# LSTM on one core: the bias row issued first, its spread ahead of the zero products, the third chunk of x behind Wh

## The chip, the cores and the metric

One core of a Trainium2 chip runs the kernel. The metric is the device time of one execution in microseconds. It is given as the median of several executions, and lower is better. One further execution was profiled, and every row below comes from it.

## What is computed

The reference is an LSTM over 128 time steps with a batch of 32 and a width of 512, whose output is added to its input. In its essence:

```python
xW = einsum('ntd,dg->ntg', x, Wx) + b        # x (32,128,512), Wx (512,2048)
def step((h, c), xw_t):
    a = xw_t + h @ Wh                        # Wh (512,2048)
    i, f, o = sigmoid(a[:, :H]), sigmoid(a[:, H:2*H]), sigmoid(a[:, 2*H:3*H])
    g = tanh(a[:, 3*H:])
    c = f * c + i * g
    h = o * tanh(c)
    return (h, c), h
out = x + all h                              # h starts as cond_1024, c as zero
```

All tensors are float32. x and the output are 8.4 MB each, Wx and Wh 4.2 MB each.

## The kernel before

**Tiling.** The 512 units are cut into four blocks j of 128. Each block sits on 32 partitions (the batch), so a tile of 128 partitions by 512 columns in PSUM holds all four gates of one time step for the whole batch. Four matmuls with 32 columns of stationary operand, one for each j, go side by side through TensorE; a "group" of four is meant where this document counts. The contraction over 512 is cut into four parts m.

**Number formats.** In the steady loop every float32 operand is split into two float16 parts (hi and lo), and three products of parts stand for one float32 product. The parts of Wx and Wh have to be made first. Until they are there, the kernel uses the float32 weights directly: `x_full` for the input products of steps 0 to 3, and `h_full_product` for the recurrent products of steps 0 to 7.

**Staging of x.** x comes in chunks of four time steps. A chunk is four DMAs of 64 KB (one for each j) into one of the two buffers of `x_raw`; VectorE transposes it (`x_turned` counts these). A second copy of each chunk goes to `x_res` ("residual"), again four DMAs, because x is added to h at the end of a step.

**The start, engine by engine.** ScalarE issues two of the four DMAs of x's first chunk, then the one of the bias row (L363 to L366), loads its table, and waits for `bias_spread`. It then copies the bias from bank PB into the four banks of steps 0 to 3 (L372, `seeded`). SyncE issues, in this order: the other half of x's first chunk, rows m = 0 and 1 of Wx, x's second chunk, row 2, the initial h (`h0_in`), row 3, rows 0 to 2 of Wh, and the last row of Wh in two halves (L232 to L246). After that it waits for `x_turned` 1 and issues x's third chunk (L247, L248), waits for `x_turned` 2 and issues the fourth, then the residuals of the first and second chunk (L251, L252). TensorE opens the four banks with a product of zeros, opens bank PB + 1, makes WARM_OPEN = 5 groups of zero products, spreads the bias row over the partitions by four products with a column of ones (L762), makes WARM_FIRST = 8 more groups of zeros, and then waits for the banks to be seeded. What follows on TensorE is in order: `x_full` for each m as row m of Wx lands, `h_full_product` for rows 0 to 2 of Wh, three groups of zeros, the two halves of the last row of Wh (L683), ten groups of zeros, and the recurrent product of step 1.

**The first steps on VectorE.** The order is written out by hand. In step 0 VectorE makes c and h, and turns h for TensorE (`hT_full`). It then waits for the whole residual of the first chunk (L587), adds h to it (`out_buf`, L589), and after that makes the last three pieces of the lo part of Wx (`first_jobs(0)`, L509, L423). Then step 1 begins with `fc` (L545). TensorE's input product of step 4, made in step 1 (`first_product`) needs all eight lo pieces.

Of the kernel before, what the change touches and what calls it, by code (L numbers as in the profile page):

```python
# [16 lines left out]
PB = 4  # L17
# [1 line left out]
PIECE = 2  # L19
RAW = BODY  # L20
PARTS = 2
WARM_OPEN = 5
WARM_FIRST = 8
WARM_START = 3
MAX_SEED_EXP = 60
WH_SHARE = 1536
# [12 lines left out]
def lstm_kernel(nc: bass.Bass, x: bass.AP, h0: bass.AP, wx: bass.AP, wh: bass.AP, bias: bass.AP,  # L39
# [18 lines left out]
    bias_rows = bias.rearrange("(p n) -> p n", p=1)  # L58

    ctx = ExitStack()  # L60
    with ctx:
        def sb(name, shape, dt):
            return ctx.enter_context(nc.sbuf_tensor(name, shape, dt))

        def sem(name):
            return ctx.enter_context(nc.semaphore(name))
# [5 lines left out]
        bias_row = sb("bias_row", [1, G * H], F32)  # L72
# [51 lines left out]
        wh_last = [sem(f"wh_last{e}") for e in range(2)]  # L124
        h0_loaded = sem("h0_loaded")
        bias_loaded = sem("bias_loaded")
# [78 lines left out]
        @block.sync  # L205
        def _(sp):
            def load_x(i, k):
                for j in range(J):
                    sp.dma_start(x_raw[Q * j:Q * j + Q, k % 2, :, :],  # L209
                                 x_units[chunk_of(i, k), j, :, :, :]).then_inc(x_raw_loaded[k % 2], 16)  # L210

            def load_residual(i, k):
                for j in range(J):
                    sp.dma_start(x_res[Q * j:Q * j + Q, k % 2, :, :],
                                 x_units[chunk_of(i, k), j, :, :, :]).then_inc(x_res_loaded[k % 2], 16)

            def chunk_dmas(i, k):
                if has_chunk(i, k + 4):
                    sp.wait_ge(x_turned, chunk_of(i, k) + 3)
                    load_x(i, k + 4)  # L220
                ends = known(i) and chunk_of(i, k) == NCH - 1
                for a, b in ((0, CH - 1), (CH - 1, CH)) if ends else ((0, CH),):
                    sp.wait_ge(out_ready, CH * chunk_of(i, k) + b)
                    for j in range(J // 2 if ends and b == CH else J):
                        sp.dma_start(out_units[chunk_of(i, k), j, :, a:b, :],
                                     out_buf[Q * j:Q * j + Q, k % 2, a:b, :]).then_inc(out_stored[k % 2], 16)
                if has_chunk(i, k + 2):
                    load_residual(i, k + 2)

            for n in range(2):  # L230
                sp.sem_inc(out_stored[n], OUT_FREE)
            for j in range(J // 2):  # L232
                sp.dma_start(x_raw[Q * j:Q * j + Q, 0, :, :], x_units[0, j, :, :, :])\
                  .then_inc(x_raw_loaded[0], 16)
            for m in range(M):
                sp.dma_start(wx_raw[:, m, :], wx_rows[m, :, :]).then_inc(wx_in[m], 16)  # L236
                if m == 1:
                    load_x(0, 1)
                if m == 2:
                    for j in range(J):  # L240
                        sp.dma_start(h0_in[Q * j:Q * j + Q, :], h0_rows[j, :, :]).then_inc(h0_loaded, 16)  # L241
            for m in range(M - 1):
                sp.dma_start(wh_raw[:, m, :], wh_rows[m, :, :]).then_inc(wh_in[m], 16)  # L243
            for e in range(2):
                sp.dma_start(wh_raw[:, M - 1, HALF * e:HALF * e + HALF],
                             wh_rows[M - 1, :, HALF * e:HALF * e + HALF]).then_inc(wh_last[e], 16)  # L246
            sp.wait_ge(x_turned, 1)  # L247
            load_x(0, 2)  # L248
            sp.wait_ge(x_turned, 2)
            load_x(0, 3)  # L250
            load_residual(0, 0)  # L251
            load_residual(0, 1)  # L252
            for k in range(2):
                chunk_dmas(0, k)
            with sp.Fori(1, LAST - 1) as i:
                for k in range(2):
                    chunk_dmas(i, k)
            for n in (LAST - 1, LAST):
                for k in range(2):
                    chunk_dmas(n, k)  # L260
            for n in range(2):
                sp.wait_ge(out_stored[n], OUT_FREE + 16 * J * (NCH // 2 + n))
# [27 lines left out]
        def _(act):  # L290
# [15 lines left out]
            def x_hi(i, k, p):  # L306
                if has_chunk(i, k):
                    n = chunk_of(i, k)
                    act.wait_ge(x_turned, n + 1)
                    act.wait_ge(x_scale_ready, n)  # L310
                    act.wait_ge(x_done, CH * n + PIECE * p - PIECE)
                    act.activation(x_part[:, HI, PIECE * p:PIECE * p + PIECE, :, :],  # L312
                                   x_turn[:, k % 2, PIECE * p:PIECE * p + PIECE, :, :], ACT.Copy,
                                   scale=f32v(x_scale[:, k % 2:k % 2 + 1])).then_inc(x_hi_ready, 1)
# [12 lines left out]
            def step(i, s):  # L327
# [32 lines left out]
                if r == 3:  # L360
                    x_hi(i, k + 2, 0)

            for j in range(J // 2, J):  # L363
                act.dma_start(x_raw[Q * j:Q * j + Q, 0, :, :], x_units[0, j, :, :, :])\
                   .then_inc(x_raw_loaded[0], 16)
            act.dma_start(bias_row[:, :], bias_rows).then_inc(bias_loaded, 16)  # L366
            act.wait_ge(spare_ready, 1)
            act.activation(spare[:, 2:3], spare[:, 0:1], ACT.Sigmoid)
            act.wait_ge(opened, PB)
# [282 lines left out]
        def _(pe):  # L652
# [91 lines left out]
            def open_bank(n):  # L744
                return nc.tensor.matmul(gates[:, n, :], zeros[:, 0:P], zeros[:, :], start=True, stop=False,
                                 skip_group_check=True)

            def warm_in(count):
                for r in range(count):
                    for j in range(J):  # L750
                        nc.tensor.matmul(gates[Q * j:Q * j + Q, PB + 1, :], zeros[:, 0:Q], zeros[:, :],
                                         start=False, stop=False, skip_group_check=True)

            pe.wait_ge(zeros_ready, 1)
            for n in range(PB):
                open_bank(n).then_inc(opened, 1)
            open_bank(PB + 1)
            warm_in(WARM_OPEN)
            pe.wait_ge(ones_ready, 1)
            pe.wait_ge(bias_loaded, 16)  # L760
            for j in range(J):
# [2 lines left out]
                    bias_row[:, :].rearrange("p (g j c) -> p j g c", g=G, j=J)[:, j, :, :],  # L764
                    start=True, stop=True, skip_group_check=True)
            last.then_inc(bias_spread, 1)
            warm_in(WARM_FIRST)
            pe.wait_ge(seeded, PB)
            pe.wait_ge(x_turned, 1)
# [62 lines left out]
```

## Time and profile before

| | us |
|---|---|
| Median of three executions | 702.13 (701.95 to 702.48) |
| The profiled execution | 701.94 |
| Its span, first to last instruction | 700.2 |
| TensorE busy | 692.3 (99%) |
| VectorE busy | 504.5 (72%) |
| ScalarE busy | 325.5 (46%) |

The profiled execution took 701.94 us, and its span is 700.2 us, so 1.74 us lie around it. All times below are counted from the start of the span. TensorE's busy time is the union of its matmuls and says little by itself, as zero products and waiting for pipelined results count as busy too.

### The profile page before, as it was taken

To read this page: it belongs to the slowest core of one execution; us is meant where nothing else is said; L and a number is where in the kernel's file an instruction comes from. 1 tells how busy PE (TensorE), PEld (TensorE's weight loads), DVE (VectorE), ACT (ScalarE), POOL (GpSimd) and SP (SyncE) were. 2 spreads that over 40 slices of the span, in tenths; PEclk is the share of its full clock that TensorE was granted. 3 is DMA by queue.
4 is the path that set the end of the run, shared out by engine and by line. 5 is a ranking of instruction groups with operands and counts; after the bars stand their busy time and mean duration, and the time that the engine had idled before them with its cause. 6 is when DMAs were issued, how large, how long until landed. Compare 5 with 4: busy or idle time off the path is not lost.

```text
span 700.2 us, 30368 instructions
## 1 busy us (share of the span) xinstructions
PE 692.3 (99%) x12301; PEld 322.8 (46%) x12301; DVE 504.5 (72%) x1865; ACT 325.5 (46%) x860; POOL 13.6 (2%) x40
## 2 busy tenths in 40 slices
PE   9999999999999999999999999999999999999996
PEld 2333444444444444444444444444444444444443
DVE  3789877767777777677777777777767777777664
ACT  4867444444444443444544444444444344444442
POOL 0000000000000000000000000000000000000000
PEclk9999999999999999999999999999999999999999
DMA  9701111011111011111001111101111101111100
GB/s 328 248 21 43 48 47 24 23 44 45 45 45 33 23 34 45 45 45 40 24 26 45 45 45 45 29 23 38 45 45 45 38 22 30 45 30 30 30 15 17
DMA packets 56869, 33.91 MB, mean 48 GB/s; under 512 B 6417, under 2 KB 55697, under 8 KB 55953
## 3 DMA queue, kind: packets, MB, share of 16 engines
q1 hardware_dynamic: 56464, 33.48, 17.4%
q8 instruction: 12, 0.20, 0.1%
q10 hardware_dynamic: 386, 0.17, 0.1%
q14 instruction: 7, 0.06, 0.0%
HBM read 25.24 MB, written 8.39 MB: 48 GB/s over the span
## 4 chain that ended last, share of the span: by engine, by line
PE 92%; DVE 3%; DMA 3%; SPq 1%; ACT 1%; issue 0%; DVEq 0%
PE gates L655 45%; PE gates L662 44%; DMA wh_raw<-in_L_cond_Wh_dram 3%; PE gates L676 3%; DVE wh_part L423 1%; ACT tc L344 0%; ACT if_act L335 0%; SPq L209 0%; DVE fc L545 0%; DVE ig L547 0%; SPq L236 0%; SPq L241 0%; DVE c L551 0%; SPq L243 0%; DVE h_full L559 0%
## 5 line engine op out<-in xcount | busy, mean ns | idle before, releaser
L655 PE MATMUL gates<-wx_part,x_part 128*32 128x512 f16 x5952 | 342.7, 379 | 0.0
L662 PE MATMUL gates<-wh_part,hT 128*32 128x512 f16 x5760 | 332.0, 379 | 0.7 <-DVE hT L571 0.4
L655 PEld LDWEIGHTS gates<-wx_part,x_part 128*32 128x32 f16 x5952 | 160.0, 97 | 164.0 <-issue 4.3
L662 PEld LDWEIGHTS gates<-wh_part,hT 128*32 128x32 f16 x5760 | 145.4, 97 | 167.5 <-DVE hT L571 36.7
L335 ACT ACTIVATE if_act<-gates,unscale 128x256 f32<-128x256 f32 x128 | 60.7, 474 | 329.5 <-PE gates L662 317.8
L545 DVE TENSOR_TENSOR fc<-if_act,c 128x128 f32<-128x128 f32 x128 | 37.5, 293 | 123.3 <-ACT if_act L335 123.2
L567 DVE SCALAR_TENSOR_TENSOR h_part<-tc,h_scale,o_act 128x64 f16<-128x64 f32 x240 | 63.8, 266 | 30.9 <-ACT tc L344 30.7
L324 ACT ACTIVATE gates<-bias_units,seed_scale 128x512 f32<-128x512 f32 x124 | 83.3, 672 | 0.0
L344 ACT ACTIVATE tc<-c 128x64 f32<-128x64 f32 x256 | 59.8, 311 | 30.9 <-DVE c L551 30.9
L571 DVE STREAM_TRANSPOSE hT<-h_part 128x64 f16<-128x64 f16 x240 | 58.9, 245 | 8.3
L339 ACT ACTIVATE o_act<-gates,unscale 128x128 f32<-128x128 f32 x128 | 62.8, 491 | 0.0
L551 DVE TENSOR_TENSOR c<-fc,ig 128x64 f32<-128x64 f32 x256 | 46.4, 223 | 4.4
L337 ACT ACTIVATE g_act<-gates,unscale 128x128 f32<-128x128 f32 x128 | 46.1, 361 | 0.0
L578 DVE SCALAR_TENSOR_TENSOR h_part<-h,h_scale,h_part 128x128 f16<-128x128 f32 x120 | 42.3, 353 | 4.2
L589 DVE TENSOR_TENSOR out_buf<-h,x_res 128x128 f32<-128x128 f32 x128 | 43.6, 341 | 0.3
L582 DVE STREAM_TRANSPOSE hT<-h_part 128x128 f16<-128x128 f16 x120 | 37.5, 312 | 4.1
L547 DVE TENSOR_TENSOR ig<-if_act,g_act 128x128 f32<-128x128 f32 x128 | 37.5, 293 | 0.0
L439 DVE STREAM_TRANSPOSE x_turn<-x_raw 128x512 f32<-128x512 f32 x31 | 35.6, 1148 | 0.0
L574 DVE TENSOR_TENSOR h<-tc,o_act 128x128 f32<-128x128 f32 x128 | 32.1, 250 | 0.5 <-ACT tc L344 0.5
L312 ACT ACTIVATE x_part<-x_turn,x_scale 128x256 f16<-128x256 f32 x60 | 29.6, 494 | 0.2 <-issue 0.2
L676 PE MATMUL gates<-wh_raw,hT_full 128*32 128x512 f32 x248 | 28.2, 594 | 0.3 <-DVE hT_full L563 0.2
L471 DVE SCALAR_TENSOR_TENSOR x_part<-x_turn,x_scale,x_part 128x256 f16<-128x256 f32 x60 | 28.4, 473 | 0.0
(67 smaller groups left out, 189.9 us busy)
## 6 DMA issues: line engine op xcount, KB each, us to landing
x_res<-in_x_dram SPq DMA_DIRECT2D x128, 64.0 KB, 1.9
x_raw<-in_x_dram SPq DMA_DIRECT2D x126, 64.0 KB, 2.0
out_dram<-out_buf SPq DMA_DIRECT2D x124, 64.0 KB, 1.6
wx_raw<-in_L_cond_Wx_dram SPq DMA_DIRECT2D x4, 1024.0 KB, 8.0
wh_raw<-in_L_cond_Wh_dram SPq DMA_DIRECT2D x3, 1024.0 KB, 13.9
wh_raw<-in_L_cond_Wh_dram SPq DMA_DIRECT2D x2, 512.0 KB, 18.0
out_dram<-out_buf SPq DMA_DIRECT2D x4, 48.0 KB, 1.6
x_raw<-in_x_dram ACTq DMA_DIRECT2D x2, 64.0 KB, 1.9
```

The costliest lines, as they stand in the source:

```text
L324: act.activation(gates[:, s % PB, :], bias_units[:, :], ACT.Copy, scale=seed_scale[:, k % 2:k % 2 + 1]).then_inc(seeded, 1)
L335: act.activation(if_act[:, u, :, :].rearrange("p a c -> p (a c)"), bank[:, 0:2 * P], ACT.Sigmoid, scale=back).then_inc(if_ready, 1)
L337: act.activation(g_act[:, u, :], bank[:, 3 * P:4 * P], ACT.Tanh, scale=back).then_inc(g_ready, 1)
L339: act.activation(o_act[:, u, :].rearrange("p (a x) -> p x a", a=M), bank[:, 2 * P:3 * P].rearrange("p (x a) -> p x a", a=M), ACT.Sigmoid, ...
L344: act.activation(of_blocks(tc[:, u, :], f), of_units(c[:, u, :], f), ACT.Tanh)\
L551: nc.vector.tensor_tensor(out=of_units(c[:, u, :], f), in0=of_units(fc[:, :], f), in1=of_units(ig[:, :], f), op=ALU.add).then_inc(c_ready, 1)
L567: nc.vector.scalar_tensor_tensor(out=h_part[:, HI, mine], in0=tc[:, u, mine], scalar=to_h, in1=o_act[:, u, mine], op0=ALU.mult, op1=ALU.mu ...
L571: nc.vector.transpose(hT[:, 1 - u, HI, MW * f:MW * f + MW, :].rearrange("p m b -> p (m b)"), h_part[:, HI, mine]).then_inc(hT_hi_ready, 1)
L589: nc.vector.tensor_tensor(out=out_buf[:, k % 2, r, :].rearrange("p (x a) -> p x a", a=M), in0=h[:, :].rearrange("p (a x) -> p x a", a=M), ...
L655: last = nc.tensor.matmul(gates[Q * j:Q * j + Q, s % PB, :], x_part[:, a, s % CH, m, :], unit_block(wx_part, b, m, j), start=False, stop=F ...
L662: last = nc.tensor.matmul(gates[Q * j:Q * j + Q, s % PB, :], hT[:, s % 2, a, m, :], unit_block(wh_part, b, m, j), start=False, stop=stop, ...
L676: last = nc.tensor.matmul(gates[Q * j:Q * j + Q, s % PB, :], hT_full[:, s % 2, m, :], raw_block(wh_raw, m, j), start=False, stop=m == M - ...
```

## The change

Three things are done. On ScalarE's queue the DMA of the bias row is issued ahead of the two DMAs of x's first chunk. On TensorE the spread of the bias comes right behind the opening of the four banks; the opening of bank PB + 1 comes after it, the five groups of zeros ahead of it are gone, and the eight behind it are four. On SyncE two waits, for both halves of the last row of Wh, stand ahead of x's third chunk, and so ahead of everything that SyncE issues after it.

```diff
@@ -19,8 +19,7 @@
-WARM_OPEN = 5
-WARM_FIRST = 8
+WARM_FIRST = 4
 WARM_START = 3
@@ -244,6 +243,8 @@
             for e in range(2):
                 sp.dma_start(wh_raw[:, M - 1, HALF * e:HALF * e + HALF],
                              wh_rows[M - 1, :, HALF * e:HALF * e + HALF]).then_inc(wh_last[e], 16)
+            for e in range(2):
+                sp.wait_ge(wh_last[e], 16)
             sp.wait_ge(x_turned, 1)
             load_x(0, 2)
             sp.wait_ge(x_turned, 2)
@@ -360,10 +361,10 @@
+            act.dma_start(bias_row[:, :], bias_rows).then_inc(bias_loaded, 16)
             for j in range(J // 2, J):
                 act.dma_start(x_raw[Q * j:Q * j + Q, 0, :, :], x_units[0, j, :, :, :])\
                    .then_inc(x_raw_loaded[0], 16)
-            act.dma_start(bias_row[:, :], bias_rows).then_inc(bias_loaded, 16)
@@ -754,8 +755,6 @@
             for n in range(PB):
                 open_bank(n).then_inc(opened, 1)
-            open_bank(PB + 1)
-            warm_in(WARM_OPEN)
             pe.wait_ge(ones_ready, 1)
             pe.wait_ge(bias_loaded, 16)
@@ -764,6 +763,7 @@
             last.then_inc(bias_spread, 1)
+            open_bank(PB + 1)
             warm_in(WARM_FIRST)
             pe.wait_ge(seeded, PB)
```

## Rows read from the trace of the kernel before

**Rows 1.** Page, chain that ended last: shares of the span by engine

```profile
PE 92%; DVE 3%; DMA 3%; SPq 1%; ACT 1%; issue 0%; DVEq 0%
```

**Rows 2.** Chain of waits, 9 to 42 us: start us, length us, what

```profile
9.84 19.00 DMA wh_raw<-in_L_cond_Wh_dram
...
28.88 0.68 PE gates L683 x8
...
38.17 3.64 PE gates L676 x32
```

**Rows 3.** Timeline of TensorE, 0 to 32 us: start, length, what, count

```profile
1.34 2.31 PE L745 MATMUL gates<-zeros 128*128 128x512 f16 x5 [1.34 <-POOL zeros L275]
3.58 2.32 PE L751 MATMUL gates<-zeros 128*32 128x512 f16 x20
5.84 1.93 PE L762 MATMUL gates<-bias_row,ones 1*32 1x512 f32 x8
7.70 3.46 PE L751 MATMUL gates<-zeros 128*32 128x512 f16 x32
10.99 13.90 PE L669 MATMUL gates<-wx_raw,x_first 128*32 128x512 f32 x128
...
29.34 2.34 PE L751 MATMUL gates<-zeros 128*32 128x512 f16 x40
```

**Rows 4.** DMA issues of six short stretches: count, KB each, us to landing

```profile
wh_raw<-in_L_cond_Wh_dram SPq DMA_DIRECT2D x1, 1024.0 KB, 11.9
...
wh_raw<-in_L_cond_Wh_dram SPq DMA_DIRECT2D x1, 1024.0 KB, 15.9
...
wh_raw<-in_L_cond_Wh_dram SPq DMA_DIRECT2D x1, 512.0 KB, 19.0
...
x_raw<-in_x_dram SPq DMA_DIRECT2D x1, 64.0 KB, 16.3
...
x_res<-in_x_dram SPq DMA_DIRECT2D x1, 64.0 KB, 6.8
...
x_raw<-in_x_dram SPq DMA_DIRECT2D x4, 64.0 KB, 2.1
```

**Rows 5.** DMA packets in 24 to 26 us, then in 26 to 28 us

```profile
DMA packets 527, 0.70 MB, mean 350 GB/s; under 512 B 62, under 2 KB 398, under 8 KB 527
...
DMA packets 826, 0.39 MB, mean 197 GB/s; under 512 B 91, under 2 KB 821, under 8 KB 826
```

**Rows 6.** Timeline of SyncE's queue, 7 to 43 us

```profile
7.87 1.45 SPq L243 DMA_DIRECT2D wh_raw<-in_L_cond_Wh_dram  x3
9.37 0.91 SPq L245 DMA_DIRECT2D wh_raw<-in_L_cond_Wh_dram  x2
10.32 13.34 SPq L209 DMA_DIRECT2D x_raw<-in_x_dram  x8
23.70 5.13 SPq L214 DMA_DIRECT2D x_res<-in_x_dram  x8
40.97 1.74 SPq L209 DMA_DIRECT2D x_raw<-in_x_dram  x4
```

**Rows 7.** Timeline of VectorE, 32 to 37 us

```profile
32.52 0.40 DVE L589 TENSOR_TENSOR out_buf<-h,x_res 128x128 f32<-128x128 f32 x1
32.83 3.67 DVE L423 SCALAR_TENSOR_TENSOR wx_part<-wx_raw,wx_scale,wx_part 128x1024 f16<-128x1024 f32 x3
36.40 0.30 DVE L545 TENSOR_TENSOR fc<-if_act,c 128x128 f32<-128x128 f32 x1
```

**Rows 8.** Timeline of ScalarE and its queue, 0 to 12 us

```profile
0.73 0.87 ACTq L364 DMA_DIRECT2D x_raw<-in_x_dram  x2
1.63 0.54 ACTq L366 DMA_DIRECT2D bias_row<-in_L_cond_b_dram  x1
...
7.90 2.05 ACT L372 ACTIVATE gates<-gates 128x512 f32<-128x512 f32 x4 [4.20 <-PE gates L762]
```

**Rows 9.** Timeline of VectorE, 0 to 6 us

```profile
4.00 1.12 DVE L616 STREAM_TRANSPOSE x_first<-x_raw 128x512 f32<-128x512 f32 x1 [2.82 <-DMA x_raw<-in_x_dram]
```

## The prediction

> **What bounds the kernel now.** The shares of the chain that ended last [rows 1] are read first: 92% TensorE. Nothing in the steady loop is touched, so what the change is worth must come from the start. The chain in order of time [rows 2] is read next. The reader is to see that until 28.84 us it is no engine's work but one transfer, the second half of the last row of Wh: issued at 9.84, landed 19.00 later. Behind it come its product (28.88, 0.68 us), the gates of step 0, h, and from 38.17 us on TensorE is the chain. So there are two questions: when does that half land, and what may then come late between it and the product that starts at 38.17 us, the recurrent product of step 2.
>
> TensorE's timeline [rows 3] says how early TensorE could be there: `x_full` begins at 10.99. VectorE's timeline [rows 7] says what stands between: `out_buf` of step 0 at 32.52, three lo pieces behind it in 3.67 us, and `fc` of step 1 at 36.40 with no idle time ahead of it. From the start of `out_buf` to the start of `fc` VectorE is packed: 36.40 - 32.52 = 3.88 us. From there to the product of step 2 it is 38.17 - 36.40 = 1.77 us. Whatever makes that one `out_buf` late makes the rest of the program late.
>
> **Bias first, spread first, zeros halved.** ScalarE's queue takes 0.54 us for the bias row and 0.87 us for two DMAs of x [rows 8]. The bias goes from 1.63 to 0.73, the x DMAs start at about 1.27 and the second at about 1.7. `x_first` began at 4.00 on the last piece to land [rows 9]; a DMA of this size takes 2.1 us to land with little beside it [rows 4], so it moves by 0 to 0.5 us. Nobody needs it before `x_full`; cost nothing.
>
> The landing of the bias isn't shown. The nearest row is the 2.1 us of a 64 KB DMA [rows 4]: about 0.73 + 2.1 = 2.8, at the latest the 5.84 us at which its product started before. The four bank openings start at 1.34 [rows 3]; five take 2.31 us with the last one's tail, the next group follows at 3.58, so 0.43 to 0.45 each, and four end near 3.1. I take 3.1 for the spread. Before, from the start of the spread to ScalarE's first copy it was 7.90 - 5.84 = 2.06 us, and four copies take 2.05 [rows 8], so the banks are seeded at 3.1 + 4.1 = 7.2 (with the latest bias, 9.95). TensorE does five groups of zeros meanwhile (2.1 us, from 4.9 to 7.0). `x_full` then begins near 7.3 instead of 10.99.
>
> It begins at a lower clock. The groups of zeros tell the level: 5 of them in 2.32 us ahead of the spread, and 10 in 2.34 us at 29.34 [rows 3], which are 1.2 and 2.4 GHz. The 13.90 us of `x_full` are 16 products of 0.86 us at the high level; at the low one each would be 1.7. If the clock rises at the moment it rose before, at the end of the zeros (about 10.7), two products are done by then and 14 end at 22.8, which is still 2 us ahead of before (10.99 + 13.90 = 24.9). The rows of Wh land at 7.87 + 11.9 = 19.8, then 2.5 us apart, the third at 8.88 + 15.9 = 24.8 [rows 4, 6]. So TensorE has done the third row of Wh by 25.7, the three zero groups by 26.4, and waits for the last row. Before it waited only 0.3 us for it. These edits alone are therefore worth at most those 0.3 us of an end that the transfer sets anyway, that is nothing.
>
> **The third chunk behind the last of Wh.** On SyncE's queue x's third chunk is issued at 10.32, right behind Wh [rows 6]. In 26 to 28 us 821 of 826 packets are the small ones of x, and only 5 are of the size of the last Wh row, where the two microseconds before had 129 of them (527 - 398) [rows 5]. A few late packets of Wh thus crawl among packets of x, and one x DMA issued at 10.32 has landed by 26.6 (16.3 later), ahead of the Wh half issued before it [rows 4, 6]. Without x, I let the two halves follow the third row at the pace of the rows ahead: (24.8 - 19.8) / 2 = 2.5 us for 1 MB, so 24.8 + 2.5 = 27.3, a gain of 1.5 us. Bounds: 26.0, by which all but five of the large packets were in, and 28.84, no gain at all. TensorE has its part done by 26.8 in each case.
>
> The Trainium skill (DMA: Bandwidth & Descriptors, "Queues, rings and completion order") says that an engine takes the descriptors of one ring in order, though later ones may finish first. By that, x issued behind Wh would take no turn from it, and the half would still land at 28.84. It is one of the rivals below. The trace only half agrees: a later x DMA did land first, by 2.2 us.
>
> Now the price. The waits hold up not one chunk but everything behind it on SyncE: four DMAs of the third chunk, four of the fourth, four of the first residual, four of the second. Before, the first residual was issued from 23.70 on, and the last of its four, issued near 25.2, landed 6.8 later, near 32.0, just ahead of the 32.52 at which VectorE needs it [rows 4, 6, 7]. Afterwards it is the twelfth DMA behind the wait. Four unhindered ones take 1.74 us at 40.97, and the first five of Wh 0.45 to 0.48 us each [rows 6]; with 0.47, eleven are 5.2 us. Landing is 2.1 us [rows 4]. The sum is 0.05 + 5.2 + 2.1 = 7.3 us behind the last Wh; with 0.44 and 1.9 it is 6.8; I take 7.1. That is 27.3 + 7.1 = 34.4.
>
> Without the residual, `out_buf` would stand at 27.3 + (32.52 - 28.84) = 31.0. So VectorE stands still for 3.4 us at L587, with the three lo pieces and `fc` of step 1 queued behind it, and TensorE waits for both. What counts for the end is 34.4 - 32.52 = +1.9 us; the earlier Wh is used up in it. TensorE's own lateness would be hidden in the same wait up to 3.4 us, so the low clock at the start is covered too; without this cover it would cost 0.86 us for each `x_full` product above the eight or so that the time to spare allows. Later chunks aren't late: the third is first read behind `fc` of step 1, and would be in by 27.3 + 4 * 0.47 + 2.1 = 31.3.
>
> **Sum.** Front part 0, last Wh -1.5, wait for the residual +3.4: +1.9. On the profiled execution's 701.94 us that is 703.8; its span would go from 700.2 to 702.1. The median of the runs stands 0.2 above the profiled one, so 702.13 + 1.9 = 704.0. The same with the bounds: 26.0 + 6.8 = 32.8, +0.3; 28.84 + 7.5 = 36.3, +3.8. About 0.2% (1.4 us) is what a measurement of this kernel can tell from no change, so this forecast lies not far above that line.
>
> **Rivals.**
>
> *Wh gains nothing.* The half lands at 28.84 because its own few packets are slow. For it speaks that only 5 packets are concerned, few enough for one slow engine; against it, the x that landed first. Then 28.84 + 7.1 - 32.52 = +3.4: 705.5.
>
> *Wh lands at once.* Its few late packets come with the rest at 26.0 to 26.4. Then +0.6 to +1.0: 702.9. For it: nearly all was in by then [rows 5].
>
> *The residual isn't late (faster).* Wh lands at 25.4, the place being the same queue, and each issue takes only 0.32 us, well below any row here: 0.05 + 3.5 + 1.9 = 5.5, and `out_buf` at 30.9. The end comes 1.6 us earlier: 700.5. It decides at 32.5 for the landing of the fourth residual. Against it: no stretch of several issues in [rows 6] goes at that pace, and rows of Wh come 2.5 us apart.
>
> *The clock falls in step 1.* TensorE's input product of step 1 needs the lo pieces, ending at 34.4 + 3.9 = 38.3, and h at 40.0. It would stand still some 2 us, do one group, and stand still 1.5 us more. Before it had no such hole [rows 2], so no row tells what follows. If the level falls to 1.2 GHz for one recurrent product, 3.4 us come on top: 1.9 + 3.4 = +5.3, 707.4. If it falls for less, less. The Trainium skill (TensorE: Matmul & The Clock Gate, "Why this matters for your kernels") warns of idle gaps between bursts as the thing that throttles the engine again; this hole is of the kind it means, and no run shown here has one.
>
> **How the numbers follow.** Forecast (704.0, its own range 703.2 to 704.8) 0.58, of which about 0.46 lies above the 0.2% line; Wh gains nothing 0.14; Wh at once 0.12; clock falls 0.08; residual not late 0.08. The range leaves out the faster case and the upper part of the clock case: 702.6 to 706.2. Slower 0.46 + 0.14 + 0.08 = 0.68, same 0.12 + 0.12 = 0.24, faster 0.08.
>
> **What would show it.** In the profile after: the L762 product at about 3.1 and `x_full` at about 7.3, its first products at the low level; the last Wh landing near 27.3 and its product right behind; SyncE's queue empty of x until then, and twelve issues before the first residual is complete; on VectorE an idle time of about 3.4 us ahead of L589, released by a DMA of `x_res`, with `out_buf` near 34.4, `fc` of step 1 near 38.3 and the recurrent product of step 2 near 40.0. From there the distance to the end is the same as before. The prediction is wrong if L589 doesn't wait, if issues take well under 0.4 us each, if TensorE still does `x_full` at the low level beyond some 19 us, or if TensorE's rows after 40 us are longer than 3.64 us for 32 matmuls.

## The result, and the profile of the changed kernel

The changed kernel takes 707.07 us (median of 6 executions, 706.67 to 708.15), the kernel before 702.26 us in the same session. The ratio is 1.0069, with a 95% interval of 1.0059 to 1.0079: slower by 4.8 us. The forecast was 704.0, slower, with a range up to 706.2. The sign was right, and the time lies outside the range.

The profiled execution took 707.15 us, its span is 705.4 us. Against the profiled execution of before that is +5.21 us. The rows below show all of it in the first 50 us. First the chain of waits of the changed kernel (start us, length us, what), to be read against [rows 2]:

```profile
9.70 17.99 DMA wh_raw<-in_L_cond_Wh_dram
27.72 0.04 issue
27.76 0.34 SPq L208
...
29.09 1.25 SPq L208
...
31.35 4.71 issue
36.06 0.38 DVE out_buf L590
36.44 3.58 DVE wx_part L424 x3
40.02 0.20 DVE fc L546
...
41.68 5.34 PE gates L677 x32
```

The last half of Wh lands at 27.72 instead of 28.84. But its product is no longer what the chain goes through. The chain goes on along SyncE's queue, through the DMAs that had been held back, into `out_buf` of step 0, the lo pieces of Wx, and step 1. The piece called "issue", 4.71 us, is the time in which VectorE waits for the residual. The profile names no releaser for it; that it is the residual is read from the landing worked out below. SyncE's timeline shows the issues (start, length, what, count), to be read against [rows 6]:

```profile
9.23 0.91 SPq L244 DMA_DIRECT2D wh_raw<-in_L_cond_Wh_dram  x2
27.76 4.48 SPq L208 DMA_DIRECT2D x_raw<-in_x_dram  x8
32.29 3.76 SPq L213 DMA_DIRECT2D x_res<-in_x_dram  x8
```

SyncE issues nothing from 10.1 to 27.76. The fourth residual DMA is issued at 33.72 (32.29 and three steps of 0.47 to 0.48) and lands 2.3 us later, at 36.02; `out_buf` starts at 36.06. VectorE's timeline, with the idle time ahead of a row in brackets, against [rows 7]:

```profile
36.06 0.38 DVE L590 TENSOR_TENSOR out_buf<-h,x_res 128x128 f32<-128x128 f32 x1 [4.72 <-issue]
36.36 3.67 DVE L424 SCALAR_TENSOR_TENSOR wx_part<-wx_raw,wx_scale,wx_part 128x1024 f16<-128x1024 f32 x3
39.94 0.28 DVE L546 TENSOR_TENSOR fc<-if_act,c 128x128 f32<-128x128 f32 x1
```

Every one of these three is 3.5 us later than before (36.06 - 32.52, 39.94 - 36.40). TensorE's timeline shows the three holes that this makes, and what follows; against [rows 3] and the last rows of [rows 2]:

```profile
3.15 1.93 PE L761 MATMUL gates<-bias_row,ones 1*32 1x512 f32 x8
...
7.36 15.79 PE L670 MATMUL gates<-wx_raw,x_first 128*32 128x512 f32 x128
...
27.74 0.64 PE L684 MATMUL gates<-wh_raw,hT_full 128*32 128x256 f32 x8 [0.34 <-DMA wh_raw<-in_L_cond_Wh_dram]
...
34.23 2.34 PE L656 MATMUL gates<-wx_part,x_part 128*32 128x512 f16 x40
37.68 0.40 PE L656 MATMUL gates<-wx_part,x_part 128*32 128x512 f16 x4 [1.11 <-DVE wx_part L424]
40.08 0.40 PE L656 MATMUL gates<-wx_part,x_part 128*32 128x512 f16 x4 [1.99 <-DVE wx_part L424]
41.68 5.34 PE L677 MATMUL gates<-wh_raw,hT_full 128*32 128x512 f32 x32 [1.21 <-DVE hT_full L564]
46.84 2.77 PE L656 MATMUL gates<-wx_part,x_part 128*32 128x512 f16 x48
49.43 3.63 PE L677 MATMUL gates<-wh_raw,hT_full 128*32 128x512 f32 x32
```

TensorE stands still for 1.11, 1.99 and 1.21 us, 4.3 us in all, with two pieces of 0.40 us of work between. The recurrent product that follows takes 5.34 us where 3.64 is normal. The windows of one microsecond say why. Columns: busy time of TensorE, weight loads, VectorE, ScalarE, GpSimd, then the granted clock, the DMA share and GB/s:

```profile
40.00:41.00 1.00, 0.40 (x4) 0.10 (x4) 0.79 (x5) 0.28 (x2) 0.00 (x0) 1.00 0.00 0
41.00:42.00 1.00, 0.32 (x4) 0.16 (x8) 0.86 (x5) 1.00 (x4) 0.00 (x0) 0.92 0.04 8
42.00:43.00 1.00, 1.00 (x8) 0.22 (x4) 0.96 (x6) 1.00 (x1) 0.00 (x0) 0.50 0.07 16
43.00:44.00 1.00, 1.00 (x8) 0.22 (x4) 1.00 (x2) 0.63 (x2) 0.35 (x1) 0.50 0.00 0
44.00:45.00 1.00, 1.00 (x10) 0.24 (x6) 1.00 (x2) 0.00 (x0) 0.00 (x0) 0.50 0.00 0
45.00:46.00 1.00, 1.00 (x15) 0.34 (x11) 0.50 (x1) 0.00 (x0) 0.00 (x0) 0.87 0.28 79
```

The granted clock falls to 0.50, the 1.2 GHz level, behind the holes, and comes back in 45 to 46 us. This costs 5.34 - 3.64 = 1.70 us. In the kernel before, TensorE had no hole there:

```profile
35.37 2.77 PE L655 MATMUL gates<-wx_part,x_part 128*32 128x512 f16 x48
38.17 3.64 PE L676 MATMUL gates<-wh_raw,hT_full 128*32 128x512 f32 x32
41.63 2.77 PE L655 MATMUL gates<-wx_part,x_part 128*32 128x512 f16 x48
44.22 3.63 PE L676 MATMUL gates<-wh_raw,hT_full 128*32 128x512 f32 x32
```

The two parts make up the whole: the recurrent product of step 2 starts 41.68 - 38.17 = 3.51 us late, the one of step 3 starts 5.21 us late (49.43 against 44.22), and 5.21 us is the difference of the profiled times.

### The profile page after: what moved, and what is told of

Same layout as the page of the kernel before. It is cut to its first block, busy times and chain, and to the rows that moved or that the text cites. A ratio compares the mean times of both kernels' runs of the same rounds, so it can differ in the third digit from the quotient of the medians.

```text
span 705.4 us, 30297 instructions
## 1 busy us (share of the span) xinstructions
PE 692.9 (98%) x12265; PEld 324.5 (46%) x12265; DVE 503.5 (71%) x1865; ACT 325.3 (46%) x860; POOL 13.5 (2%) x40
## 4 chain that ended last, share of the span: by engine, by line
PE 90%; DVE 3%; DMA 3%; SPq 2%; issue 1%; ACT 1%; DVEq 0%
PE gates L663 44%; PE gates L656 44%; DMA wh_raw<-in_L_cond_Wh_dram 3%; PE gates L677 2%; SPq L208 1%; DVE wh_part L424 1%; DVE wx_part L424 1%; ACT tc L345 0%; ACT if_act L336 0%; DVE fc L546 0%; DVE ig L548 0%; SPq L240 0%; SPq L235 0%; DVE c L552 0%; DVE out_buf L590 0%
## 5 line engine op out<-in xcount | busy, mean ns | idle before, releaser
L677 PE MATMUL gates<-wh_raw,hT_full 128*32 128x512 f32 x248 | 30.1, 625 | 1.8 <-DVE hT_full L564 1.4
```

Source lines behind the costliest of these rows:

```text
L677: last = nc.tensor.matmul(gates[Q * j:Q * j + Q, s % PB, :], hT_full[:, s % 2, m, :], raw_block(wh_raw, m, j), start=False, stop=m == M - ...
```

## The experiments

Two theories stood against each other for each part of the loss. For the wait: it is the place of the residual behind twelve issues, and what VectorE has queued behind its wait; or it is the front edits, or the waits as such. For the long product: an idle TensorE lets the clock fall; or something else slows the product. All ratios are to the kernel before, run on the same chip.

### The two halves of the change by themselves

```diff
 # without the waits: the changed kernel, less
-            for e in range(2):
-                sp.wait_ge(wh_last[e], 16)
```

> The changed kernel without the two waits ahead of x's third chunk; the bias row and the zeros stay as changed. Theory (all of the loss sits behind the waits): the last Wh lands near 28.8 us as before, the first residual near 32, out_buf of step 0 at 32.5, the recurrent product of step 2 at 38.2, about 702.2. Rival A (the earlier start of the input products at the low clock, or one fewer stretch of zeros, costs something): above 703. Rival B (the earlier Wh comes from the front edits and not from the waits): the last Wh lands near 27.7 here too, and the time is about 701.1.

Measured: 702.41 us, ratio 1.0005 (0.9995 to 1.0015). The profile showed more than expected. TensorE's timeline of this kernel:

```profile
25.14 1.07 PE L675 MATMUL gates<-wh_raw,hT_full 128*32 128x512 f32 x8 [1.06 <-DMA wh_raw<-in_L_cond_Wh_dram]
...
29.23 0.95 PE L682 MATMUL gates<-wh_raw,hT_full 128*32 128x256 f32 x8 [1.95 <-DMA wh_raw<-in_L_cond_Wh_dram]
29.93 3.78 PE L750 MATMUL gates<-zeros 128*32 128x512 f16 x40
```

The front edits do bring TensorE to the last Wh early, and all they buy is a wait of 1.95 us for it. In this profiled execution (703.28 us) the clock fell at the end of that wait (granted clock 1.00 in 28 to 29 us, 0.71 in 29 to 30, 0.50 in 30 to 31), and ten groups of zeros took 3.78 us instead of 2.34, past the moment at which h was ready. So the last Wh lands as late as before (29.2), rival B is out, and the front edits by themselves show no gain.

```diff
 # the waits only: the kernel before, with
+            for e in range(2):
+                sp.wait_ge(wh_last[e], 16)
             sp.wait_ge(x_turned, 1)
```

> The kernel before with the two waits alone. Theory: the last Wh lands at 27.7, the residual at 36.0, VectorE stands still at out_buf and TensorE's clock falls as in the changed kernel: 707.1 within 0.3. TensorE is ready for the last Wh only at 28.5 here, 0.8 later than in the changed kernel, and that is hidden in the wait for the residual. Rival (the front edits carry a part of the loss): 705.5 or less.

Measured: 707.34 us, ratio 1.0065 (1.0048 to 1.0082). The waits alone are the whole loss. The residual was complete at 35.3, 0.7 earlier than in the changed kernel, as none of SyncE's issues behind the wait was a long one here. But the recurrent product of step 2 took 6.53 us instead of 5.34, which took that back and more:

```profile
40.93 6.53 PE L678 MATMUL gates<-wh_raw,hT_full 128*32 128x512 f32 x32 [1.21 <-DVE hT_full L565]
```

The granted clock was 0.50 from 40 to 46 us here, against about 42 to 45 in the changed kernel, though the holes ahead of it were shorter (0.49, 1.99 and 1.21 us). Why it stayed down longer is not shown.

### The place of the residual on SyncE's queue

```diff
 # residual first          # residual second (in place of the first)
+load_residual(0, 0)        load_x(0, 2)
 load_x(0, 2)              +load_residual(0, 0)
 sp.wait_ge(x_turned, 2)    sp.wait_ge(x_turned, 2)
 load_x(0, 3)               load_x(0, 3)
-load_residual(0, 0)       -load_residual(0, 0)
 load_residual(0, 1)        load_residual(0, 1)
```

> The changed kernel with the first residual issued first behind the two waits, ahead of x's third and fourth chunk. Theory (it is the queue position of the residual that costs): its fourth DMA is issued at 27.76 + 3 * 0.47 = 29.2 and lands near 31.4, out_buf of step 0 at 31.4 with a wait of 0.1 to 0.3 us, no hole in TensorE's work in step 1, full clock; the gain of the earlier Wh (28.84 - 27.72 = 1.1) is left: 701.1 to 701.4. If one of the first four issues is a long one, as the fourth was in the changed kernel (1.25 us instead of 0.43), out_buf comes at 32.3: 702. Rival (the waits themselves, or x's third chunk late, cost more): above 703.

Measured: 701.7 us, ratio 0.9993 (0.9983 to 1.0003). One long issue of 1.20 us did fall into the first four, and VectorE waited 0.66 us for the residual. The profile names h as what it waited for, but h was done at 31.32; the fourth residual DMA, issued at 29.08, landed 2.8 us later, at 31.9:

```profile
31.98 0.38 DVE L590 TENSOR_TENSOR out_buf<-h,x_res 128x128 f32<-128x128 f32 x1 [0.66 <-DVE h L575]
```

> The changed kernel with the first residual issued behind x's third chunk and ahead of the fourth: eight DMAs behind the waits instead of twelve. Theory (each DMA ahead of it costs one issue of 0.47 us, and each 0.47 moves the end as long as VectorE waits): residual complete 4 * 0.47 = 1.9 us earlier than in the changed kernel, near 34.1, or 34.9 where a long issue of 1.2 us falls into the eight; fc of step 1 near 38.0. If the hole on TensorE, about 3 us instead of 4.3, still lets the clock fall: 705.2. If it doesn't: 703.6. Rival (the time to the residual is the rate at which the small packets land, and not the number of issues): complete at 36 as before, 707.

Measured: 703.61 us, ratio 1.0028 (1.0017 to 1.004). `out_buf` came at 34.23 us, and the recurrent product of step 2 kept its length:

```profile
34.23 0.38 DVE L590 TENSOR_TENSOR out_buf<-h,x_res 128x128 f32<-128x128 f32 x1 [2.91 <-issue]
39.86 3.64 PE L677 MATMUL gates<-wh_raw,hT_full 128*32 128x512 f32 x32 [1.21 <-DVE hT_full L564]
```

So four, eight and twelve DMAs behind the waits put `out_buf` at 31.98, 34.23 and 36.06 us, and the end at 701.7, 703.6 and 707.1. Of the last step of 3.5 us, 1.8 is the queue and the rest the clock: with eight, TensorE still stood still for 1.48 and 1.21 us, and the next product took 3.64 us. Two of its seven executions, at 704.65 and 706.33, had a granted clock of 0.997 and 0.995 against 0.999 in the others. The clock may have fallen behind the hole in these two, but that isn't shown: three of the thirty executions of the kernel before in the same session, at 703.49 to 704.67, had 0.995 or 0.996 as well.

### What is queued on VectorE behind the wait

```diff
 # step 0 only, in essence
+                first_jobs(0)                      # the lo pieces of Wx
                 dve.wait_ge(x_res_loaded[0], ...)
                 nc.vector.tensor_tensor(out=out_buf[...], in0=h, in1=x_res, op=ALU.add)
-                first_jobs(0)
```

> The changed kernel, but in step 0 VectorE makes the three lo pieces of Wx ahead of the wait for the residual instead of behind it; SyncE's order stays as changed. Theory (the residual costs through what is queued behind it on VectorE): the pieces run from 31.4 to 35.0, out_buf at 36.0, fc of step 1 at 36.4 instead of 39.9, so the recurrent product of step 2 starts near 38.2 as in the kernel before, no low clock: 702.3 (701.9 to 702.7). Rival (the late x chunks delay something else by then, or the clock falls in the 1.2 us that TensorE stands still): above 703.5.

Measured: 701.64 us, ratio 0.999 (0.998 to 0.9999), 0.3 us below the expected range. VectorE's timeline of this kernel, with SyncE's order as in the changed one:

```profile
31.08 3.68 DVE L424 SCALAR_TENSOR_TENSOR wx_part<-wx_raw,wx_scale,wx_part 128x1024 f16<-128x1024 f32 x3
35.74 0.38 DVE L593 TENSOR_TENSOR out_buf<-h,x_res 128x128 f32<-128x128 f32 x1 [0.98 <-DMA x_res<-in_x_dram]
36.04 0.28 DVE L546 TENSOR_TENSOR fc<-if_act,c 128x128 f32<-128x128 f32 x1
```

The residual is as late as ever, 35.7, and the loss against the kernel before is gone, the low clock with it. The cost of the wait was, for the most part, the 3.67 us of lo pieces that stood behind it; 0.98 us of it is left here, ahead of `fc`.

### The fallen clock by itself

```diff
 # first_product, step 1
                 for m in range(M):
+                    if m >= 2:
+                        warm_in(5 if m == 2 else 9)
                     pe.wait_ge(wx_lo_ready, 2 * (m + 1))
                     last = x_product(s, HI, LO, m)
                 last.then_inc(x_done, 1)
+                warm_in(5)
```

> The changed kernel with groups of zero products put into the hole of step 1 on TensorE (5, 9 and 5 groups: 4.1 us), which are added to the unused bank. Theory (1.7 us of the loss are the fallen clock): the recurrent product of step 2 still starts near 41.7, but takes 3.64 us and not 5.34, and the time is 707.1 - 1.7 = 705.4. Rival (the long recurrent product has another cause than an idle TensorE, such as the work of other engines beside it): 5.3 us and 707.1 stay.

Measured: 705.35 us, ratio 1.0044 (1.0028 to 1.0061). TensorE's timeline of this kernel:

```profile
37.78 2.12 PE L755 MATMUL gates<-zeros 128*32 128x512 f16 x36
39.95 0.40 PE L656 MATMUL gates<-wx_part,x_part 128*32 128x512 f16 x4
40.17 1.25 PE L755 MATMUL gates<-zeros 128*32 128x512 f16 x20
41.56 3.64 PE L677 MATMUL gates<-wh_raw,hT_full 128*32 128x512 f32 x32
```

With zeros in the holes the product starts at the same time and takes 3.64 us. The granted clock was 1.00 in 35 to 46 us here. So the 1.7 us are the clock, and in the changed kernel it fell because TensorE had nothing to do.

### Both orders, with and without the other parts

> The changed kernel with both new orders: the first residual first behind the waits, and the lo pieces of Wx ahead of out_buf. Theory: out_buf no longer stands between the pieces and step 1; the pieces end near 35.0, fc of step 1 at 35.3, the recurrent product of step 2 at 37.0, 1.1 us earlier than before: 701.1 (700.8 to 701.4). Rival (what is left is not on VectorE, the gain of the earlier Wh is lost elsewhere): 702 or more.

Measured: 700.62 us, ratio 0.9978 (0.9969 to 0.9987). The residual first behind the waits, and the lo pieces ahead of `out_buf`: by the ratios this beats the kernel before by about 1.5 us and the changed one by about 6.4 us. Its TensorE timeline has no hole left in step 1:

```profile
27.40 0.64 PE L689 MATMUL gates<-wh_raw,hT_full 128*32 128x256 f32 x8 [0.29 <-DMA wh_raw<-in_L_cond_Wh_dram]
...
33.89 2.77 PE L661 MATMUL gates<-wx_part,x_part 128*32 128x512 f16 x48
36.67 3.64 PE L682 MATMUL gates<-wh_raw,hT_full 128*32 128x512 f32 x32
```

> The same as the kernel with both new orders, but with the old front: the bias row last, thirteen groups of zeros. Theory: TensorE is ready for the last Wh at 28.5 where the clock rises late, as in the profile of the kernel before, and the last Wh lands at 27.7; so this is later than its fellow by 0.8 us in such runs, 701.9, and equal to it in runs in which the clock rises ahead of the input products. Rival (the front edits are worth nothing in any run): both the same within 0.2 us.

Measured: 700.88 us, ratio 0.9983 (0.9974 to 0.9992). This kernel and the one with the new front differ by 0.26 us, inside both intervals. In its profile the clock had risen ahead of the spread of the bias (1.06 us instead of 1.93), and the input products began at 9.00 us; so the case in which the theory gives the front edits a price wasn't met there. What the front edits are worth stays open; the medians allow a few tenths of a microsecond.

> The changed kernel without the two waits and with VectorE's new order in step 0 (lo pieces of Wx ahead of out_buf). It differs from the kernel with both new orders only in what stands behind Wh on SyncE's queue and when. Theory (x traffic behind Wh delays its last half by 1.1 to 1.5 us, and the waits are worth that once nothing else is late): the last Wh lands at 28.8 to 29.2, time 701.8 to 702.1, which is 1.2 to 1.5 us above the 700.6 of its fellow. Rival (the gain of that kernel comes from VectorE's order alone): 700.6 to 700.9.

Measured: 702.22 us, ratio 0.9999 (0.999 to 1.0008). By the ratios that is 1.5 us above its fellow with the waits and the residual first. The last Wh landed at 28.9 here and at 27.4 there. The place of the residual differs too, but VectorE waited for it in neither. The gain of the best kernel thus needs the waits; VectorE's order alone shows no gain.

```diff
-WARM_START = 3
+WARM_START = 11     # the changed kernel without the two waits
```

> The changed kernel without the two waits, with eleven instead of three groups of zeros ahead of the last row of Wh (8 more: 1.7 us). Without them TensorE stood still for 1.1 and 1.9 us there, and the zeros and the product behind ran at the low clock. Theory (the clock fell for want of work): the ten groups of zeros behind the last Wh take 2.34 us and not 3.78, in the profile and in nearly all runs, with the slower runs of that kernel (703.3, 703.5, 705.1) gone; median 702.1 to 702.3. Rival (the slower runs have another cause, such as a late transfer): they stay, with the granted clock at 0.995 to 0.998.

Measured: 702.53 us, ratio 0.9997 (0.9987 to 1.0008). In the profile the ten groups of zeros behind Wh took 2.34 us, and none of eleven executions had a granted clock below 0.998 (slowest 703.02). That doesn't show that the clock made the slowest executions of the kernel without the waits: its slowest, 705.05 us, had a granted clock of 0.998, and the kernel before had five of its 21 executions beside it above 703 us, four of them with 0.999 or 1.00. The median didn't move. In the profile the added zeros cost nothing, as TensorE's weight loads still waited for Wh behind them (PEld is the loading of weights):

```profile
28.74 0.16 PEld L682 LDWEIGHTS gates<-wh_raw,hT_full 128*32 128x32 f32 x8 [0.57 <-DMA wh_raw<-in_L_cond_Wh_dram]
```

Why the median is no better than without them is not shown.

## Why the prediction was right or wrong

**What bounds the start: right.** The landing of the last half of Wh set the time before, and TensorE's being ready earlier bought nothing (702.41 without the waits).

**The front edits: right within 0.1 us in this profile, but for x.** The spread began at 3.15 (3.1 forecast), the input products at 7.36 (7.3). They ran at the low level at first: their weight loads came 0.86 us apart up to 10.75 and 0.43 apart from 11.37 on (clock up at 10.7 forecast). The move of x's first chunk, put at 0 to 0.5 us, was 0.75 here and 1.2 to 3.1 us in the eight other profiles with this front; it cost nothing, as forecast.

**The last Wh earlier: right mechanism, gain overestimated.** 27.72 against 27.3 forecast and 28.84 before: a gain of 1.1 us, not 1.5. So the rivals in which Wh gains nothing, or lands at once, are out. In the eight profiled kernels with the waits it landed between 27.4 and 27.7, in the four without between 28.7 and 29.2. The prediction also weighed what the Trainium skill says (DMA: Bandwidth & Descriptors, "Queues, rings and completion order"), that an engine takes the descriptors of one ring in order, and drew from it that Wh would still land at 28.84. That inference failed: x traffic issued behind Wh does delay its landing, by these profiles. Why, for example by which engine or memory port, no run here tells.

**The wait for the residual: right mechanism, too short.** This term was +7.1 us from the landing of Wh to the residual; it measured 36.02 - 27.72 = 8.3. Of the 1.2 us missing, 0.8 is one issue that took 1.25 us instead of 0.43 (chain above), 0.2 is a landing of 2.3 us instead of 2.1, and 0.2 is that the prediction took 7.1 where its own sum gave 7.3. The profile before had such an issue too, hidden; I had taken issues as equal. Together with the Wh term this makes +3.5 us instead of +1.9. That alone would have given 705.6, inside the range and outside the likeliest case's own.

**The clock: the step that failed.** It was put as a rival with a chance of 0.08 and a price of 3.4 us for one product at the low level; the sum had nothing for it. The granted clock was 0.995 to 0.997 in all executions of the changed kernel, so it seems to have fallen in each. In the profiled one it cost 1.70 us, since the clock came back when about half of the product's work was done. Of the holes two were forecast (2 and 1.5 us; measured 1.99 and 1.21), and one of 1.11 us ahead of them was not. What failed is the reading of their consequence: these stalls on TensorE had a price beyond themselves. The granted clock went to 0.50 behind them, and with zeros in the holes it stayed up and the 1.7 us went away. The Trainium skill (TensorE: Matmul & The Clock Gate, "Why this matters for your kernels") warns of idle gaps between bursts of matmuls, as they bring the low clock back. The trace agrees in kind, though the page speaks of longer gaps than any single one here. The 707.4 of that rival lies near the measured time by luck: its wait was 1.6 us too short and its clock term 1.7 us too dear.

**The faster rival** needed the residual by 32.5 us, with Wh landed at 25.4 and issues of 0.32 us. Neither was seen (27.72; 0.43 us, and one of 1.25). The best kernel is faster by another way, by its order of work.

## What to carry to other kernels

A wait put on an issuing queue holds back everything behind it, not the transfer it is meant for: count the issues (0.47 us each here, now and then one of 1.2) up to the first that someone needs, and add its landing. On the consumer's side, look at what is queued in order behind its wait; moving 3.67 us of ready work ahead of it took away the whole loss. And when a change makes TensorE idle by some microseconds, price the clock with it: holes of 4.3 us in all cost 1.70 us more in the product behind, holes of 3.7 us with the waits only cost 2.89 us, and holes of 2.7 us with the residual second cost none in its profile.

## What the runs showed of the hardware

Small DMAs of x (64 KB each) issued behind the large ones of Wh on the same queue delayed the landing of the last 512 KB of Wh: by 1.1 us between the two kernels of the change, and by 1.0 to 1.8 us over all twelve profiles. Which of engine, queue or memory the two share in this isn't shown.

The first x chunk, moved back by only 0.55 us on ScalarE's queue, was transposed at 4.75 us in the profile of the changed kernel, against 3.7 to 4.6 in the three profiles with the old front. In the eight others with the new front it was transposed at 5.2 to 7.1 us, and the input products began as late as 8.27 instead of 7.36. That it meets the rows of Wx, already on their way by then, is a possible reason that no run tests. The delay was hidden each time behind the wait for Wh.

In eleven of the twelve profiled executions one DMA issue of SyncE took 1.2 to 1.7 us instead of 0.43 (0.9 in the twelfth), at a different place in the queue (the fourth behind the waits in the changed kernel, among x's second chunk in the kernel with the waits only). Its cause stays open.
